# Attention stage with a five-product pseudo-inverse on a transposed iterate, query scores in four 32-row groups, column-group weighting, and one ScalarE table set loaded by hand

### Which function is being tuned?

```python
x = x + nystrom_attention(layernorm(x))        # this stage: 16 heads of 16, 64 landmarks
x = x + fp4_ffn(layernorm(x))
x = x + state_space(layernorm(x))
x = x + mixture_of_experts(layernorm(x))

def nystrom_attention(h):
    q, k, v = split(h @ Wqkv + bqkv);  q = q * 0.25
    q_l, k_l = means of 32 successive rows of q, k            # 64 landmarks per head
    attn1 = softmax(q @ k_l.T); attn2 = softmax(q_l @ k_l.T); attn3 = softmax(q_l @ k.T)
    V = attn2
    for _ in range(6):
        KV = attn2 @ V
        V = 0.25 * V @ (13 I - KV @ (15 I - KV @ (7 I - KV)))
    return (attn1 @ (V @ (attn3 @ v))) @ Wout + bout
```

### What was edited?

The iterate is now the transpose of V. With Y = A V, a turn computes Y and its transpose, Y Y, Y (3.75 I - 1.75 Y + 0.25 Y Y) and the new transposed V: five products, three evictions on ScalarE and three operations on VectorE, in PSUM banks 5 and 7 by turns. There are 30 products, four slots to a step. The transposes of the exponentials use bank 4 alone, and the products with v of a step are spread over the next one. In the query loop the scores are made with 32 contracted rows at a time in four banks, without a second set; the weighting gives the transposed output directly, in four column groups, and a second product with ones gives the sums; ScalarE inverts them as exp(-ln(s)). VectorE multiplies, and the output transposes and their copy are gone. The one ScalarE table set is loaded ahead of the loop over batches. The constants lose one of their three scaled identities.

```diff
-    CHAIN = 57
+        xTp xT pv py pty pyt pu pw pvt s3 nm3 e3 t3 eta etb av avs avt dm fac avn w2p w2 s1 d1 e1 t1 e1t o ln rd aot y xu xb dve batch""")
+    CHAIN = 40
     GROUP = 4
     CHUNKS = N // 512
     STEPS = KD * CHUNKS
-    SUBSTEPS = 6 * PINV_STEPS - 1
+    SUBSTEPS = 5 * PINV_STEPS
...
-        vi = sb("vi", [P, PAIRS, MARKS])
-        viT = sb("viT", [P, PAIRS, MARKS])
-        kvT = sb("kvT", [P, PAIRS, MARKS])
+        yi = sb("yi", [P, PAIRS, MARKS])
+        yiT = sb("yiT", [P, PAIRS, MARKS])
+        ui = sb("ui", [P, PAIRS, MARKS])
...
+        w2 = sb("w2", [P, PAIRS, 2, DH])
+        head_ones = sb("head_ones", [P, 2, DH])
...
-        def pinv_product(n):
-
-            return n % 6 if n < SUBSTEPS - 1 else 5
-
-        def pinv_slots(p, place):
-
-            n = 5 * p + place
+        Y, YT, Y2, Z, VT = range(5)
+
+        def pinv_slots(step, place):
+
+            n = 4 * step + place
             return [n] if n < SUBSTEPS else []
+
+        def pinv_bank(n):
+            return ps[:, (5, 7)[n % 2], :].rearrange("p (r j) -> p r j", j=MARKS)
...
                     def pinv_out(n):
-                        what = pinv_product(n)
-                        if what not in (0, 2, 3):
-                            return
-                        need(dve, s["pv"], b, SUBSTEPS, n + 1)
-                        eye, factor = {0: (0, -1.0), 2: (1, -1.0), 3: (2, -0.25)}[what]
-                        dve.scalar_tensor_tensor(out=wi[:], in0=bank7, scalar=factor,
-                                                 in1=eyes[:, eye, None, :].broadcast_to((P, PAIRS, MARKS)),
-                                                 op0=ALU.mult, op1=ALU.add).then_inc(s["pe"], 1)
+                        turn, what = n // 5, n % 5
+                        of = pinv_bank(n)
+                        eye = lambda m: eyes[:, m, None, :].broadcast_to((P, PAIRS, MARKS))
+                        if what == Y:
+                            need(dve, s["py"], b, PINV_STEPS, turn + 1)
+                            dve.scalar_tensor_tensor(out=ui[:], in0=yi[:], scalar=-1.75, in1=eye(0),
+                                                     op0=ALU.mult, op1=ALU.add).then_inc(s["pty"], 1)
+                        if what == Y2:
+                            need(dve, s["pv"], b, SUBSTEPS, n + 1)
+                            need(dve, s["pty"], b, PINV_STEPS, turn + 1)
+                            dve.scalar_tensor_tensor(out=ui[:], in0=of, scalar=0.25, in1=ui[:],
+                                                     op0=ALU.mult, op1=ALU.add).then_inc(s["pu"], 1)
+                        if what == Z:
+                            need(dve, s["pv"], b, SUBSTEPS, n + 1)
+                            dve.scalar_tensor_tensor(out=wi[:], in0=of, scalar=-1.0, in1=eye(1),
+                                                     op0=ALU.mult, op1=ALU.add).then_inc(s["pw"], 1)
...
                     def centre(t):
-                        base = 2 * (t % 2)
                         need(dve, s["s1"], b, 16, t + 1)
-                        sim = ps[:, base:base + 2, :].rearrange("p c (h j) -> p (c h) j", j=MARKS)
-                        link(dve.tensor_reduce(mx1[:, t % 2, :], sim, X_AXIS, ALU.max))
+                        sim = ps[:, 0:GROUP, 0:KD * P].rearrange("p g (c j) -> p g c j", j=MARKS)
+                        top = mx1[:, t % 2, :].rearrange("p (g c) -> p g c", g=GROUP)
+                        link(dve.tensor_reduce(top, sim, X_AXIS, ALU.max))
                         need(dve, s["t1"], b, 16, t - 1)
-                        dve.tensor_tensor(e1[:, t % 2, :, :], sim, mx1[:, t % 2, :, None].broadcast_to((P, HEADS, MARKS)),
+                        dve.tensor_tensor(e1[:, t % 2, :, :].rearrange("p (g c) j -> p g c j", g=GROUP), sim,
+                                          top[:, :, :, None].broadcast_to((P, GROUP, 2 * KD, MARKS)),
                                           ALU.subtract).then_inc(s["d1"], 1)
 
                     def weigh(t):
-                        need(dve, s["o"], b, 16, t + 1)
-                        o = ps[:, 6, 0:HEADS * (DH + 1)].rearrange("p (h d) -> p h d", d=DH + 1)
-                        link(dve.reciprocal(rd[:, t % 2, :, None], o[:, :, DH:DH + 1]))
-                        need(dve, s["t2"], b, 16, t - 1)
-                        dve.tensor_tensor(ao[:, t % 2, :].rearrange("p (h d) -> p h d", d=DH), o[:, :, 0:DH],
-                                          rd[:, t % 2, :, None].broadcast_to((P, HEADS, DH)), ALU.mult).then_inc(s["ao"], 1)
+                        need(dve, s["rd"], b, 16, t + 1)
+                        need(dve, s["y"], b, 16, t - 1)
+                        dve.tensor_tensor(aoT[:, t % 2, :, :], ps[:, 6, 0:D].rearrange("p (k n) -> p k n", k=KD),
+                                          rd[:, t % 2, :, :], ALU.mult).then_inc(s["aot"], 1)
 
                     def update(t):
                         i = b * BATCH_TILES + t
                         need(dve, s["y"], b, 16, t + 1)
                         need(dve, s["xb"], b, 16, t + 1)
-                        dve.tensor_tensor(sh.x[:, i, :], sh.x[:, i, :], ps[:, 7, 256:512], ALU.add).then_inc(s["xu"], 1)
+                        dve.tensor_tensor(sh.x[:, i, :], sh.x[:, i, :], ps[:, 7, 0:D], ALU.add).then_inc(s["xu"], 1)
                         need(dve, s["xu"], b, 16, t + 1)
                         ins = dve.bn_stats(sh.stats[:, i, :], sh.x[:, i, :])
                         if t == BATCH_TILES - 1:
                             ins.then_inc(s["batch"], 1)
 
-                    steps_of([(0, centre), (3, update), (2, weigh)])
+                    steps_of([(3, weigh), (0, centre), (4, update)])
...
+                act.preload_act_table_set("natural_log_exp_and_others")
...
                     def pinv_out(n):
-                        what = pinv_product(n)
-                        if what in (0, 2, 3):
-                            return
-                        need(act, s["pv"], b, SUBSTEPS, n + 1)
-                        act.copy({1: kvT, 4: vi, 5: viT}[what][:], bank7).then_inc(s["pe"], 1)
+                        what = n % 5
+                        if what in (Y, YT, VT):
+                            need(act, s["pv"], b, SUBSTEPS, n + 1)
+                        if what == Y:
+                            act.copy(yi[:], pinv_bank(n)).then_inc(s["py"], 1)
+                        if what == YT:
+                            act.copy(yiT[:], pinv_bank(n)).then_inc(s["pyt"], 1)
+                        if what == VT:
+                            act.copy(a2T[:], pinv_bank(n)).then_inc(s["pvt"], 1)
...
+                    def invert_sums(t):
+                        need(act, s["o"], b, 16, t + 1)
+                        need(act, s["aot"], b, 16, t - 1)
+                        of = rd[:, t % 2, :, :]
+                        act.activation(of, ps[:, 6, D:2 * D].rearrange("p (k n) -> p k n", k=KD), ACT.Ln).then_inc(s["ln"], 1)
+                        need(act, s["ln"], b, 16, t + 1)
+                        act.activation(of, of, ACT.Exp, scale=-1.0).then_inc(s["rd"], 1)
+
+                    steps_of([(1, take_e1T), (0, exponent), (2, invert_sums)])
...
                     def pinv(n):
 
-                        need(pe, s["pe"], b, SUBSTEPS, n)
-                        if n == 0:
-                            need(pe, s["xT"], b, 2, 2)
-                        lhsT, rhs = [(a2T, vi), (vi, a2T), (kvT, wi), (kvT, wi), (viT, wi), (wi, viT)][pinv_product(n)]
-                        each_head(lhsT, rhs).then_inc(s["pv"], 1)
+                        turn, what = n // 5, n % 5
+                        if what in (Y, YT):
+                            need(pe, s["xT"], b, 1, 1)
+                            need(pe, s["pvt"], b, PINV_STEPS, turn)
+                        if what == Y2:
+                            need(pe, s["py"], b, PINV_STEPS, turn + 1)
+                            need(pe, s["pyt"], b, PINV_STEPS, turn + 1)
+                            need(pe, s["pty"], b, PINV_STEPS, turn + 1)
+                        if what == Z:
+                            need(pe, s["pu"], b, PINV_STEPS, turn + 1)
+                        if what == VT:
+                            need(pe, s["pw"], b, PINV_STEPS, turn + 1)
+                        lhsT, rhs = {Y: (a2T, a2), YT: (a2, a2T), Y2: (yiT, yi), Z: (yiT, ui), VT: (wi, a2T)}[what]
+                        each_head((5, 7)[n % 2], lhsT, rhs).then_inc(s["pv"], 1)
...
                     def turn_e3(step, member):
                         need(pe, s["e3"], b, 32, 4 * step + member + 1)
-                        need(pe, (s["eta"], s["etb"])[member % 2], b, 16, 2 * step + member // 2)
+                        if member:
+                            need(pe, (s["eta"], s["etb"])[(member - 1) % 2], b, 16, 2 * step + (member - 1) // 2 + 1)
+                        else:
+                            need(pe, s["etb"], b, 16, 2 * step)
                         for j in range(4):
```

(139 more changed lines are left out.)

18 lines of the change are left out of this document (6 added, 12 removed).

### What did one profiled run look like?

The page is one execution under the profiler, slowest core; times in us unless marked ns, Lnnn a source line. Parts: engine busy times, 40 slices in busy tenths (PEclk is TensorE's granted clock), DMA queues, the critical chain, the costliest instruction groups (busy, mean ns, idle before and its releaser), DMA issues. The chain is left out here.

```text
span 3468.9 us, 51778 instructions
## 1 busy us (share of the span) xinstructions
PE 2880.2 (83%) x17132; PEld 2001.3 (58%) x17133; DVE 1719.9 (50%) x2908; ACT 1005.5 (29%) x2250; POOL 993.1 (29%) x1048
## 2 busy tenths in 40 slices
PE   5898888888888499999976777776289999999994
PEld 2676676667667266666653344764246666666662
DVE  4464455455446888888855453337512222222222
ACT  2343333343333222222212233651012222222220
POOL 1001001001000455555531222224277081001885
PEclk9998888998988699999996887558689999999997
DMA  3000000000000500000000000006133131111333
GB/s 114 2 1 2 2 2 2 2 2 2 2 2 21 207 29 1 0 0 0 0 15 19 31 25 24 1 8 214 62 118 121 46 106 57 45 45 54 103 109 102
DMA packets 89603, 146.95 MB, mean 42 GB/s; under 512 B 12824, under 2 KB 67736, under 8 KB 89240
## 3 DMA queue, kind: packets, MB, share of 16 engines
q1 hardware_dynamic: 75400, 104.66, 9.0%
q0 software_dynamic: 14016, 39.86, 3.5%
HBM read 71.08 MB, written 73.40 MB: 42 GB/s over the span
## 5 line engine op out<-in xcount | busy, mean ns | idle before, releaser
L2207 PE MATMUL moe_ps<-moe_w,moe_xT 128*128 x1216 | 549.8, 595 | 1.7 <-ACT moe_xT L2235 1.7
L2255 DVE TENSOR_TENSOR moe_y<-moe_sg,moe_ps 128x512 f32<-128x512 f32 x152 | 104.6, 688 | 705.1 <-PE moe_ps L2207 669.8
L2207 PEld LDWEIGHTS moe_ps<-moe_w,moe_xT 128*128 128x128 f32 x1216 | 231.9, 191 | 230.0 <-issue 222.3
L1141 PE MATMUL ffn_ps_gu<-ffn_w_gu_T,ffn_xqT 128*128 128x352 f32 x1024 | 322.7, 469 | 5.0 <-DVE ffn_h L1106 4.5
L2224 PE MATMUL moe_ps<-moe_w,moe_yT 128*128 x1216 | 287.5, 379 | 0.0
L331 POOL TENSOR_TENSOR x<-x,att_bo 128x256 f32 x64 | 46.3, 758 | 794.3 <-DVE att_xn L350 794.3
L1141 PEld LDWEIGHTS ffn_ps_gu<-ffn_w_gu_T,ffn_xqT 128*128 128x128 f32 x1024 | 190.7, 191 | 122.1 <-issue 25.5
L2099 POOL DMA_INDIRECT moe_ya<-rows_out,moe_pos x128 | 125.0, 977 | 469.1 <-issue 341.0
L1162 PE MATMUL ffn_ps_y<-ffn_w_d_T,ffn_hqT 128*128 128x256 f32 (+1 forms) x768 | 195.3, 396 | 51.2 <-ACT ffn_hqT L1030 49.9
L2224 PEld LDWEIGHTS moe_ps<-moe_w,moe_yT 128*128 128x128 f32 x1216 | 219.3, 190 | 23.6
L1162 PEld LDWEIGHTS ffn_ps_y<-ffn_w_d_T,ffn_hqT 128*128 128x128 f32 (+1 forms) x768 | 135.2, 189 | 100.8 <-ACT ffn_hqT L1030 66.4
(11 more groups left out here) (347 smaller groups left out, 5564.7 us busy)
## 6 DMA issues: line engine op xcount, KB each, us to landing
rows_in<-ffn_zeros SPq DMA_DIRECT2D x38, 512.0 KB, 5.4
moe_xi<-rows_in SPq DMA_DIRECT2D x152, 128.0 KB, 2.1
rows_out<-moe_yo SPq DMA_DIRECT2D x152, 128.0 KB
x<-in_hidden SPq DMA_DIRECT2D x8, 1024.0 KB, 12.0
gate_scratch<-ssm_gate SPq DMA_DIRECT2D x16, 512.0 KB, 2.6
ssm_gin<-gate_scratch SPq DMA_DIRECT2D x16, 512.0 KB, 3.7
moe_w<-in_w1T SPq DMA_DIRECT2D x2, 4096.0 KB, 19.6
out<-x POOLq DMA_DIRECT2D x12, 512.0 KB, 3.6
```

The source lines that it names most:

```text
L1141: ins = pe.matmul(ps_gu[:, n, 0:FF_HALF], xqT[:, slot, k * P:(k + 1) * P], w_gu_T[:, k, n * FF_HALF:(n + 1) * FF_HALF], start=(k == 0), st ...
L2207: ins = pe.matmul(ps[:, 1 + 2 * slot + half, :], xT4[:, slot, k * P:(k + 1) * P], w1[:, k, bass.ds(expert * (2 * INTER) + half * INTER, IN ...
L2255: dve.tensor_tensor(y[:, slot, :], sg[:, slot, :], ps[:, 2 + 2 * slot, :], ALU.mult).then_inc(s["y"], 1)
```

### How long did it take before?

| | |
|---|---|
| time, median of 3 runs | 3477.01 us (3464.24 to 3478.53) |
| profiled execution | 3470.67 us, its span 3468.9 us |
| TensorE busy over the span | 2880.2 us (83%) |
| VectorE, ScalarE busy over the span | 1719.9 us (50%), 1005.5 us (29%) |
| first and last start of a query score product | 209.2 us, 1092.8 us |
| second loop, window 376 to 480 us of batch 2 | TensorE 92.64 us busy, VectorE 43.23, ScalarE 38.97, granted clock 0.89 |
| one turn of the query loop, from one start of the scores to the next (524.11 to 528.99) | 4.88 us |
| TensorE in such a turn: scores, transposes of the output, weighting | 1.13, 0.44, 1.87 us |
| TensorE in the second loop: product with v of one step (32 instructions, 128x32 weights, 128 columns) | 1.08 us |

### What was predicted before the run?

TensorE's products and waits were to count in the pseudo-inverse, a VectorE-ScalarE ring in the query loop: 3477 - 36 + 7, with the profiled execution before some us under the median, gave 3444 us, 3418 to 3474 eight times in ten.

### Faster or slower?

Change in run time: -2.3%.

The changed kernel takes 3389.78 us (median of 4 runs, 3388.11 to 3392.93) against 3470.62 us of the kernel before beside it: a ratio of 0.977, 95% interval 0.9744 to 0.9795.

The account below looks back on a forecast made before the run.

Parts of the forecast that it names:

- 9 us a batch: Pseudo-inverse loop: the whole saving of products, waits and landmark copies less added costs, 36 us for four batches.
- 7.2 us of products: Pseudo-inverse loop: 35 products drop to 30, so five of 1.44 us of TensorE work go per batch.
- 3 us of waits: Pseudo-inverse loop: two banks and the attention products spread between the others hide part of the waits, per batch.
- 1 us of landmark copies: Pseudo-inverse loop: one landmark copy on ScalarE and one on VectorE go, saving 1 us.
- the last step: Pseudo-inverse loop: two products move into its last step, counted against the saving with no size of their own.
- The steady turn of the query loop: Query loop: a ring of VectorE and ScalarE operations, 4.66 us, about 4.9 with handovers, against 4.88 before.
- TensorE's relief: Query loop: TensorE loses about 1.5 us of 4.7 a tile, which buys nothing because the ring bounds the turn.
- 6 to 8 us lost in all: Query loop: the deeper pipeline adds about 1 us per batch and the ring 1 us more.
- The lag: Query loop: the deeper pipeline adds about 1 us per batch.
- My way to a slower kernel: Query loop: TensorE, two thirds busy, granted 1.2 GHz; 70 us more, about 3515 us; chance of slower 0.09.

### Why was the prediction wrong?

**The main cause.** The change saved 81 us (3470.6 to 3389.8) in two independent halves. With the pseudo-inverse's change alone the kernel took 3438.8 us, 33 less than before; with the query loop's change alone 3429.8 us, 42 less. The first half is mostly TensorE work that is not done any more: 30 products of 1.44 us a batch, not 35; with one product per turn made twice, so 36 again, 42 of the 81 us were gone. The second half is mostly the drain of the query loop at the end of each batch, when no new tile enters: its last three intervals between updates went from 18.8 to 6.5 us in the second batch. A part of that, some 17 us of the 47 in four drains, is the TensorE clock (an estimate): it was at 1.2 GHz for 9.3 to 13.5 us of each drain before, and never in those of the changed kernel.

**The pseudo-inverse: right in size, its terms only in part.** I took 9 us a batch, 36 us in all: 7.2 us of products, 3 us of waits, 1 us of landmark copies, less a little for the last step. The second loops went from 451.1 to 414.5 us, 36.6 us less. Three steps of each batch run at the full clock in every kernel and separate two of the terms. They took 39.8 us before, 37.2 us in the changed kernel with one product per turn made twice, and 33.4 us in the changed one. The first two hold 15 products, the last 12, so 3.8 us are the products and 2.6 us the waits: in three of eight steps nearly as much as I took for the waits of a batch. The waits were thus worth more than I took, and the clock did not help: the second loops ran at granted clocks of 0.96, 0.85, 0.96 and 0.89 before, in 108.5, 119.0, 108.6 and 115.0 us for the same instructions, and at 0.90 after. That the sum came out within 1 us is partly luck. The copies and the longer last step were not measured apart.

**The steady turn of the query loop: right in kind.** A ring is a closed chain of operations whose length is the shortest turn of the loop. I named the one of maximum, subtraction, exponential, Ln, Exp and multiplication, summed its rows to 4.66 us and added 0.24 us of handovers, so that the turn would stay near 4.88. The rows after show four handovers of 0.03 us and two overlaps of 0.1 us, where an instruction starts before the recorded end of the one ahead of it, and the turn is 4.65 us. That is 0.23 us in some 11 turns of each batch, 10 us in all. TensorE's relief I took as 1.5 us a tile, though the terms that I named add up to 1.8; it was 1.2 us, from 4.88 us busy per turn to 3.66. That it buys nothing in the steady turn holds: with the scores made twice, or with those of before (1.13 us instead of 0.73), the turn stayed 4.66 us. A multiplication moved behind the subtraction opened this ring and gained nothing, since one through the single weighting bank, 4.77 us long, took its place.

**The step that failed: "6 to 8 us lost in all" in the query loop.** It was worked out from the steady turn alone, with the drain put at nothing. The loop of before takes 94 us a batch, not 16 x 4.88 = 78, and 19 of them lie between the last four updates. There no scores are left, VectorE's long operations are gone, and the ring does not exist. What counts there is one tile's chain and TensorE's order. Before, weighting, reciprocal, division, transposes, copy, output product and the next weighting stood in one line, 4.69 us at the full clock. After, transposes and copy are gone, the weighting takes 1.08 us and not 1.87, and the output product, one tile later, runs beside Ln and Exp of the next tile: 1.7 to 2.6 us. The last three intervals of the four drains went from 73.3 us (16.9 + 18.8 + 18.8 + 18.7) to 26.0: 47 us. The lag that I counted as a pure loss of 1 us a batch costs more in the filling, the time to the first update: 17.4 us over four batches. Drain +47, twelve other intervals +16, filling -17: 46 us gained where I had 7 lost, and that is the whole error of 53 us in that loop. Drain and filling are not independent, as a longer lag moves work from the end to the start; taken from the start of the last tile's scores to the last update, the four drains went from 87.7 to 57.0 us, 31 of the 46. Which share of the drain is due to the later output product and which to the transposed weighting was not separated.

**The clock: no slowdown.** My way to a slower kernel was 1.2 GHz in the query loop with TensorE two thirds busy. TensorE was 79% busy there at a granted clock of 1.00 in the window of 44 us. The clock helped instead: before, the last 9.6 us of the drain were at 0.51, and a drain turn took 6.79 us, not 4.69; three turns at the full clock would be 14.1 us, so of the 12.3 us gained in the second batch about 4.7 are the clock's, an estimate, and 7.6 the chain's. Over the four drains that is 17 us for the clock. After, the drain was over some 4 us before the clock fell.

That the drain ends sooner does not explain this alone. From the start of the last tile's scores, the clock fell after 11.6, 5.9, 5.9 and 6.3 us in the kernel before, and after 11.3, 6.1, 6.1 and 6.1 us with only the pseudo-inverse changed; the changed drain lasts 14.7 us and would have been caught too. In the changed kernel the clock fell after 18.4 to 18.6 us, and in every other kernel with the new query loop after 15.7 us or more, also with the scores made twice and TensorE 87% busy in the steady turn. So the new loop keeps the clock up longer. TensorE was 100% busy in the steady turns of the two kernels with the early fall and 76 to 87% in the others, but the drains differ as well, and no run separates the two.

**The table set.** With one set for both, Ln and Exp alternate without loading: 0.36 and 0.42 us, back to back, and the changed kernel has no table load inside the loop over batches. By the Trainium skill, "ScalarE: Activation LUTs", section "Table sets: the hidden batching unit", one set holds both exp and ln; the trace agrees. Before, one load of 1.28 us per batch lay between two batches, at 303.04 us for the second, 5 us before ScalarE's first copy there (309.38), and cost nothing that can be seen: the first loops of the last three batches took 60.9 to 63.7 us before and 63.3 to 63.6 after.

**The four row groups.** The scores went from 1.13 to 0.73 us of TensorE, far from half. The Trainium skill, "TensorEngine Tiling (Array Packing)", section "Theoretical Speedup", gives up to 2x for 64 contracted rows and up to 4x for 32. This case measures 1.5 times between the two. It was worth nothing here: with the scores of before put back the kernel took 3382.7 us, 7 less than the changed one (3382.4 to 3388.2 against 3388.1 to 3392.9). Its filling was 0.9 us shorter in two of the four batches, where the first tiles' scores need not wait for a single set of banks; the rest of the 7 us is not explained.

### What carries over to other kernels?

A software-pipelined loop has three prices, filling, turn and drain, and a ring that holds the steady turn is absent in the drain. With 16 turns and four repeats, the three last intervals gained 47 us and the longer filling took 17 back, while all the other turns together gained 16, so compare the loop's whole length with its count times its turn before writing that relief on an engine buys nothing. Where a reordering opens a ring, look first for the one that the new order closes through the next single buffer, here 0.1 us longer. Take a ring as the plain sum of its durations, unless rows show gaps. Compare whole loops only at like granted clocks, or compare stretches that all run at the full one.

### What did the runs show of the hardware?

Kernels with the old query loop spread by as much as 37 us from run to run, those with the new one by 3 to 11. The kernel before took 3455.87 us at a mean granted clock of 0.894 and 3483.38 us at 0.885, with only the pseudo-inverse changed 3411.35 us at 0.894 and 3448.48 us at 0.885; with the new query loop alone it was 3429.7 to 3432.3 us at 0.891 to 0.894. So the same instructions cost up to 1.1% more when more of the time is at 1.2 GHz. The kernels with the smaller spread are those whose query loop is held by VectorE and ScalarE and not by a TensorE that is 100% busy; that this is the reason was not tested. The clock also fell right after a stretch in which TensorE had been 100% busy for tens of microseconds and then 82% (9.32 of 11.4 us), where I had looked for it only under light load.

The duration that the profile gives ScalarE's exponential, 1.06 us, overlaps the start of the Ln behind it by 0.1 us (730.22 + 1.06 = 731.28, Ln at 731.18); both run on one engine.
